# A fused perceiver layer: the opening in another order, one bound summed later, and twelve ternary chunks ahead in place of fourteen

**Trace summary.** The page is one execution under the profiler, slowest core; times in us unless marked ns, Lnnn a source line. Parts: engine busy times, 40 slices in busy tenths (PEclk is TensorE's granted clock), DMA queues, the critical chain, the costliest instruction groups (busy, mean ns, idle before and its releaser), DMA issues.

```text
span 1041.4 us, 20758 instructions
## 1 busy us (share of the span) xinstructions
PE 1009.1 (97%) x8856; PEld 778.6 (75%) x8856; DVE 676.6 (65%) x1095; ACT 496.0 (48%) x869; POOL 285.0 (27%) x145
## 2 busy tenths in 40 slices
PE   8899999999999899989899999999999999999998
PEld 7678888888998677777797444444445999999987
DVE  6434454554354478886997999999987755464601
ACT  3365455441123344542223887777889433434320
POOL 2100000000032033123424465665666322222200
PEclk9999999999999899999999999999999999999999
DMA  9322320016114523146224423323343644645431
GB/s 273 112 92 93 139 75 32 22 62 203 41 42 182 152 92 100 55 123 213 74 90 191 153 104 119 132 96 127 132 131 104 221 149 156 201 145 192 163 104 50
DMA packets 73965, 128.50 MB, mean 123 GB/s; under 512 B 5840, under 2 KB 43728, under 8 KB 73616
## 3 DMA queue, kind: packets, MB, share of 16 engines
q1 hardware_dynamic: 73872, 127.16, 36.8%
HBM read 97.52 MB, written 29.36 MB: 122 GB/s over the span
## 4 chain that ended last, share of the span: by engine, by line
PE 85%; DVE 9%; ACT 3%; issue 2%; DMA 1%; SPq 0%; POOL 0%; DVEq 0%; POOLq 0%
PE pj L853 21%; PE pj L802 21%; PE pj L451 20%; PE pj L628 10%; PE tr L421 7%; PE sc L505 2%; PE sc L528 2%; PE pj L539 1%; DVE xt_lo L1419 1%; DVE wb L1649 1%; DVE gsum L1646 1%; DVE xd L1694 1%; DMA wnat<-in_L_attn_w_qkv 1%; DVE stats L1700 1%; PE sc L438 1%
## 5 line engine op out<-in xcount | busy, mean ns | idle before, releaser
L853 PE MATMUL pj<-ternP,hsplit 128*128 128x256 bf16 x2048 | 228.1, 273 | 0.5 <-issue 0.5
L853 PEld LDWEIGHTS pj<-ternP,hsplit 128*128 128x128 f16 x2048 | 199.2, 98 | 23.2 <-issue 0.6
L376 POOL TENSOR_TENSOR wb<-wb,gscale 128x1024 bf16<-128x1024 bf16 x64 | 124.2, 1940 | 285.8 <-DVE wb L1651 285.8
L628 PE MATMUL pj<-owt,ot_hi 128*128 128x256 f16 x1024 | 171.5, 274 | 3.5 <-DVE xd L1694 3.3
L451 PE MATMUL pj<-xt_hi,wboth 128*128 128x512 f32 x512 | 162.0, 411 | 3.2 <-DVE xt_lo L1419 1.8
L802 PE MATMUL pj<-xf_hi,ternP 128*128 128x512 f16 x512 | 154.9, 379 | 0.0
L802 PE MATMUL pj<-xf_lo,ternP 128*128 128x512 f16 x512 | 154.9, 379 | 0.0
L628 PE MATMUL pj<-owt,ot_lo 128*128 128x256 f16 x512 | 140.3, 274 | 0.0
L1252 ACT ACTIVATE turned<-tr,up 128x128 bf16<-128x128 bf16 x256 | 69.6, 383 | 103.6 <-PE tr L421 103.6
L628 PEld LDWEIGHTS pj<-owt,ot_hi 128*128 128x128 f16 x1024 | 99.7, 98 | 16.3 <-DVE xd L1694 3.2
L451 PEld LDWEIGHTS pj<-xt_hi,wboth 128*128 128x128 f32 x512 | 93.4, 193 | 22.2 <-issue 2.0
(11 more groups left out here) (162 smaller groups left out, 1407.3 us busy)
## 6 DMA issues: line engine op xcount, KB each, us to landing
wf<-in_L_ffn_W_fc SPq DMA_DIRECT2D x32, 512.0 KB, 3.8
ternary_kept<-turned SPq DMA_DIRECT2D x64, 256.0 KB, 2.0
ternP<-ternary_kept SPq DMA_DIRECT2D x64, 256.0 KB, 2.8
wf<-in_L_ffn_W_proj SPq DMA_DIRECT2D x32, 512.0 KB, 4.6
xs<-in_x SPq DMA_DIRECT2D x8, 512.0 KB, 10.6
wnat<-in_L_xattn_Wq SPq DMA_DIRECT2D x8, 512.0 KB, 3.3
scan<-in_L_xattn_Wout SPq DMA_DIRECT2D x8, 512.0 KB, 5.4
scan<-in_L_attn_w_fc SPq DMA_DIRECT2D x8, 512.0 KB, 5.0
```

The costliest lines, as they stand in the source:

```text
L376: nc.gpsimd.tensor_tensor(part, part, gscale[u][:, :].unsqueeze(2).to_broadcast([P, GR, GROUP]), ALU.mult).then_inc(tern_ready, 1)
L628: last = nc.tensor.matmul(part, ot[op][:, k, i * P:(i + 1) * P], owt[pair][:, :, wp, k, :], start=(k == 0 and op == wp and i % 2 == 0), st ...
L853: last = nc.tensor.matmul(pj[s][n][:, (i % 2) * WIDE:(i % 2 + 1) * WIDE], hsplit[:, blk, part, i * P:(i + 1) * P], ternP[c // 2 % 2][:, :, ...
```

**Timings so far.**

| what | us |
|---|---|
| median of 3 runs | 1042.09 (1040.96 to 1042.35) |
| the profiled execution | 1043.18, its span 1041.4 |
| TensorE busy | 1009.1 (97%) |
| VectorE busy | 676.6 (65%) |
| ScalarE busy | 496.0 (48%) |
| GpSimd busy | 285.0 (27%) |
| second pass: products of half a pair, then a group of transposes (chain of waits, 885 to 925 us) | 6.99 and 0.45 |
| second pass: ScalarE's eight copies of one chunk (timeline at 906.64 us) | 2.18 |

**Task.**

```python
x = x + xattn(layernorm(x), ctx, Wq, Wkv, Wout)     # 16 heads; q = ln(x) @ Wq.T, k, v = split(ctx @ Wkv.T)
x = x + attn(layernorm(x), w_qkv, b_qkv, w_fc, b_fc)  # 16 query heads, one head of keys and values, causal
h = square(relu(x_n @ ternary(W_fc).T))               # x_n = layernorm(x)
x = x + rms_norm(h) @ ternary(W_proj).T

def ternary(w):                                       # groups of 64
    scale = clip(mean(abs(wg)), 1e-8); return clip(round(wg / scale), -1, 1) * scale
```

**Change tried.** In the opening, TensorE makes 52 warming transposes instead of 90 (and 8 more before the values product), and the transposes of tiles 2 to 7 move: 2 and 3 behind the values product, 4 behind the keys product, 5 to 7 between parts of the first half of the query product. ScalarE and VectorE take the tiles and weights in the matching order. The sum over partitions of the self-attention keys' and values' bounds (`bound_sums(1, 3)`) moves from the middle of the first round to its end. READY goes from 14 to 12: VectorE quantises one chunk less in the last self round and in the last whole output step, TensorE transposes two chunks less between the output projection and the start of the hidden phase, and the chunks of the later phases are made two steps later, so that in the second pass a chunk is stored and loaded in the same step of the DMA program.

```diff
--- before.py
+++ after.py
@@ -281,7 +281,7 @@
             return range(3 * (t - 1), min(3 * t, 2 * NB))
 
         turned_in = {}
-        READY = 14
+        READY = 12
         RING = 4
         PROJECTIONS = 4 * NB + 1
 
@@ -306,7 +306,6 @@
             return [owt[b // 2][:, b % 2, part] for part in range(2)]
 
         STEPS = NB
-        WARM = 90
         WHOLE = STEPS - 2
         ADDS = WHOLE + 4
         WIDE = 2 * P
@@ -382,16 +381,14 @@
                 if b > 2:
                     scale_ternary(b - 3, (b + 1) % 2)
             scale_ternary(NB - 3, 1)
-            scale_ternary(NB - 2, 0)
             pool.wait_ge(bias_wide_in, 16)
             add_bias(0)
             add_bias(1)
+            scale_ternary(NB - 2, 0)
+            add_bias(2)
             scale_ternary(NB - 1, 1)
-            add_bias(2)
-            scale_ternary(NB, 0)
-            scale_ternary(NB + 1, 1)
             add_bias(3)
-            for c in range(NB + 2, READY - 1):
+            for c in range(NB, READY - 1):
                 scale_ternary(c, c % 2)
             pool.wait_ge(ow_split, NB)
             normalise(2, xd)
@@ -535,31 +532,41 @@
                 transpose_group([vT[:, (4 * g + m) * P:(4 * g + m + 1) * P] for m in range(4)])
 
             pe.wait_ge(const_done, 2)
-            for _ in range(WARM):
-                nc.tensor.transpose(pj[0][0][:, 0:P], ident[:, :], ident[:, :])
+            def keep_clock(n):
+                for _ in range(n):
+                    nc.tensor.transpose(pj[0][0][:, 0:P], ident[:, :], ident[:, :])
+
+            keep_clock(52)
             tile_transposes(0, 0)
             tile_transposes(0, 1)
             pe.wait_ge(ctx_in, 32)
             for g in range(4):
                 (spare_group if g % 2 else transpose_group)(
                     [ctxnat[:, 2 * g + tt, k * P:(k + 1) * P] for k in range(KC) for tt in range(2)])
+            kv_weight_transposes(0)
+            keep_clock(8)
+            wait_norm()
+            project(0, [k_[:, 1] for k_ in kvt], ct, range(KC), KC)
             tile_transposes(0, 2)
             tile_transposes(0, 3)
-            kv_weight_transposes(0)
-            wait_norm()
-            project(0, [k_[:, 1] for k_ in kvt], ct, range(KC), KC)
             pe.wait_ge(wnat_in, 16)
             weight_group(0)
             weight_group(1)
+            half = groups_made()
             project(1, [k_[:, 0] for k_ in kvt], ct, range(KC), KC)
-            wait_transposed()
+            tile_transposes(0, 4)
+            wait_groups(half)
             pe.wait_ge(v_ready, 1)
-            project(0, wt[0], xt, range(KD), KD, (0,))
+            project(0, wt[0], xt, range(3), KD, (0,))
+            tile_transposes(0, 5)
+            project(0, wt[0], xt, range(3, 5), KD, (0,))
+            tile_transposes(0, 6)
+            project(0, wt[0], xt, range(5, 7), KD, (0,))
+            tile_transposes(0, 7)
+            project(0, wt[0], xt, (7,), KD, (0,))
             pe.wait_ge(wnat_in, 32)
             weight_group(0)
             weight_group(1)
-            for i in range(4, TT):
-                tile_transposes(0, i)
             wait_norm()
             project(0, wt[0], xt, range(KD), KD, (1,))
 
@@ -725,12 +732,10 @@
                 pe.wait_ge(y_added, ADDS * p + WHOLE - 1)
                 output_bank(WHOLE, 0, 0, 1)
                 if p == 1:
-                    ternary_transposes(READY - 4)
+                    ternary_transposes(READY - 2)
                 output_bank(WHOLE, 0, 2, 3, 4, 5, 6, 7)
                 output_bank(WHOLE, 1, *range(NB))
                 pe.wait_ge(y_added, ADDS * p + WHOLE)
-                if p == 1:
-                    ternary_transposes(READY - 3)
                 output_bank(WHOLE + 1, 0, 0, 1)
                 tile_transposes(p + 1, 0)
                 output_bank(WHOLE + 1, 0, 2, 3, 4, 5)
@@ -776,8 +781,6 @@
                 if attend:
                     probs_transposes(1, t - 2, 0)
                     probs_transposes(1, t - 2, 1)
-                else:
-                    bound_sums(1, 3)
                 q(3, 4)
                 if attend:
                     values_product(1, t - 2, 0, 1)
@@ -788,6 +791,7 @@
 
             pe.wait_ge(kdup_in, 16)
             self_round(1, 1, False)
+            bound_sums(1, 3)
             for t in range(2, NB):
                 self_round(t, t % 2, True)
             output_projection(1)
@@ -821,7 +825,6 @@
             tile_transposes(2, 7)
             whole = groups_made()
             hidden_product(1, first, (5, 6, 7))
-            ternary_transposes(READY - 2)
             wait_groups(whole)
             hidden_product(0, (1,))
             pe.wait_ge(y_added, 2 * ADDS)
@@ -1023,30 +1026,26 @@
                 if j < 2:
                     load_out_block(6 + j)
                 load_wf(NB + 3 + j)
-            keep_ternary(READY - 5)
-            load_wf(READY)
-            for c in range(READY - 4, READY - 2):
-                keep_ternary(c)
+            keep_ternary(READY - 3)
             sp.wait_ge(y_full, 2 * WHOLE)
             for c in range(2):
                 load_ternary(c)
-            load_wf(READY + 1)
+            keep_ternary(READY - 2)
             sp.wait_ge(bias_added, 4)
             for c in range(2, RING):
                 load_ternary(c)
             sp.wait_ge(x_added, 2)
             sp.dma_start(spill, xd[:, :, :]).then_inc(x_spilled, 16)
-            keep_ternary(READY - 2)
 
             def feed(c):
 
-                if c > 0 and (c < HB or c % 2 == 0):
+                if 0 < c < HB:
                     load_ternary(c + RING - 1)
                 made = made_in(c)
                 if made is not None:
                     load_wf(made + 2)
                     keep_ternary(made - 1)
-                if c > HB and c % 2 == 1:
+                if c >= HB:
                     load_ternary(c + RING - 1)
 
             def reload(j):
@@ -1170,16 +1169,17 @@
             norm(0, range(2))
             for g in range(4):
                 round_high(ct[0][:, :, g * 2 * P:(g + 1) * 2 * P], (KC, 2 * P), x_hi, g % 2 == 1)
-            norm(0, range(2, 4))
             kv_weight_high()
             deviations(0, 2)
             take_projection(0, vT, v_ready)
+            norm(0, (2, 3))
             weight_high(0, 0)
             weight_high(0, 1)
+            norm(0, (4,))
             deviations(0, 3)
+            norm(0, (5, 6, 7))
             weight_high(1, 0)
             weight_high(1, 1)
-            norm(0, range(4, TT))
             take_projection(1, kT, k_ready)
 
 
@@ -1287,15 +1287,12 @@
                         if b > 4:
                             to_bf16(NB + b - 4)
                     take_ternary(NB + 1)
-                    to_bf16(NB + 4)
-                    take_ternary(NB + 2)
-                    to_bf16(NB + 5)
+                    to_bf16(READY)
+                    take_ternary(READY - 2)
 
             def norm_by_quarters(n):
 
                 deviations(n, 0)
-                if n == 2:
-                    take_ternary(READY - 3)
                 deviations(n, 1)
                 norm(n, (0, 1))
                 deviations(n, 2)
@@ -1348,8 +1345,6 @@
 
 
             norm_by_quarters(2)
-            take_ternary(READY - 2)
-            to_bf16(READY)
 
             def take_hidden(c, u):
 
@@ -1602,17 +1597,19 @@
             for g in range(4):
                 part = (slice(None), slice(0, KC), slice(g * 2 * P, (g + 1) * 2 * P))
                 low_part(ct[1][part], f32(ct[0][part]), (KC, 2 * P), x_hi, xh, g % 2 == 1)
-            norm_low(0, range(2, 4))
             kv_weight_low()
-            for quarter in (2, 3):
-                first_stats(quarter)
-                moments(0, quarter)
-                inverse(0, quarter)
+            first_stats(2)
+            moments(0, 2)
+            inverse(0, 2)
+            norm_low(0, (2, 3))
             weight_low(0, 0)
             weight_low(0, 1)
+            first_stats(3)
+            moments(0, 3)
+            inverse(0, 3)
+            norm_low(0, (4, 5, 6, 7))
             weight_low(1, 0)
             weight_low(1, 1)
-            norm_low(0, range(4, TT))
 
             def cross_round(t, u, attend):
                 kv_weight_low()
@@ -1743,13 +1740,13 @@
                 out_low(p, NB - 1)
                 weight_block(3)
                 if p == 1:
-                    banks.skip(6)
+                    banks.skip(5)
                 for step in range(WHOLE):
                     add_step(step)
                     if 1 <= step < NB - 3:
                         weight_block(step + 3)
-                    if p == 1:
-                        quantise(NB - 1 + step, (step + 1) % 2, True)
+                    if p == 1 and step < WHOLE - 1:
+                        quantise(NB - 2 + step, step % 2, True)
                 last_add(0)
                 last_add(1)
                 norm_low(p + 1, (0, 1))
@@ -1777,7 +1774,8 @@
```

(4 more changed lines are left out.)

**Estimate beforehand.** The prediction took TensorE to bound the kernel, busy for 1009.1 of 1041.4 us, so its waits count. Its terms summed as 8.5 + 3 + 3 - 7 = 7.5 us gained, so 1034.5 us, from 1026 to 1043.

**After the run.** Change in run time: +0.91%.

| | us |
|---|---|
| kernel before, median of 4 runs | 1041.62 (1040.96 to 1042.35) |
| changed kernel, median of 4 runs | 1051.12 (1048.56 to 1053.77) |
| ratio | 1.0091, 95% interval 1.0063 to 1.0120 |
| profiled execution of the changed kernel, and its span | 1048.56, 1046.8 |

The change costs 9.5 us. The runs of the changed kernel also lie further apart, 5.2 us against 1.4 us.

The account below looks back on a forecast made before the run.

Parts of the forecast that it names:

- the passage: Change from the hidden phase to the second pass, where ScalarE is busy: about 3 us lost, within the 7 us.
- The opening, counted at 8.5 us: Opening: VectorE's low parts of tiles 4 to 7 follow at once, so the query product's second half starts 8.5 us sooner.
- the 38.6 that VectorE's work alone would have given: Opening: low parts of tiles 4 to 7 end at 32.99 + 0.70 + 4.89 = 38.6 us, before at 47.50.
- The bound sums, counted at 3 us: Sums of the keys' bounds waited 3.6 us for ScalarE's copy of the values; at the round's end 3 us gained.
- The output projection, counted as 3 us gained: Last output steps: one chunk fewer shortens VectorE's queue ahead of waits of 3.3 and 2.6 us; 3 us gained.
- The second pass, counted as 7 us lost: Second pass: an odd chunk's copies, store and load take about 7.4 us, half a pair 7.4; 7 us lost.
- perhaps 0.2 us in each: Second pass: a loss of perhaps 0.2 us in each of 15 pairs, more where a 1 MB reload is queued.
- The strongest way to the other side: Second pass: every pair waits about 1.2 us for ternary weights, 18 us with the passage, about 1049 us; slower overall 0.16.

**Why the prediction was wrong.**

The forecast was 1034.5 us, a gain of 7.5: 8.5 from the opening, 3 from the later bound sums, 3 in the output projection, less 7 in the second pass. The kernel became slower, 1051.12 us against 1041.62.

**The main cause is the step from fourteen to twelve chunks ahead.** Alone, in the kernel before, it took 1059.79 us against 1041.96, 17.8 us more, where the forecast counted 4 us lost (3 gained in the output projection, 7 lost in the second pass); the opening and the bound sums alone took 1033.66, 8.3 us less. The chunks arrive too late in three places: 3.4 us of the 18.1 between the profiled spans were lost before the second pass, 5.6 at the passage into it and 9.1 within it.

- *The opening, counted at 8.5 us.* Right in direction, a little large: alone it gave 6.2 us. The step that was off is that VectorE sets the end of the opening. In the trace after, TensorE first waits 2.06 us for the context, which lands only at 15.16 us; from 27.6 to 40.4 us it is TensorE's own products and transposes that follow each other without a pause; and the second half of the query product starts at 42.47 us, not at the 38.6 that VectorE's work alone would have given (47.63 before).
- *The bound sums, counted at 3 us.* Near in size, but by another way. With them on top of the opening the kernel took 2.4 us less (1033.66 against 1036.07, with runs that overlap). The wait for the values went, as forecast: 4.43 us with the opening alone, 3.56 before. But VectorE makes the scales and quantises a chunk before it masks the next scores, and it is done with this no sooner; so TensorE waits for those scores 2.63 us, and 1.63 us in a later round, 4.26 in all. The forecast had not counted this return. What was gained is the clock, which it had not counted either: from 340 to 350 us the granted clock was 0.73 with the opening alone, and 1.00 with the sums at the round's end; TensorE's busy time in the self rounds fell from 118.4 to 116.2 us. That the size came near is luck.
- *The output projection, counted as 3 us gained.* Wrong in sign: with twelve chunks alone 3.4 us were lost by the end of the hidden phase. That VectorE has one chunk fewer between the last output steps holds, and the waits of 3.3 and 2.6 us there fell to 0.4 and nothing. But the last self round quantises one chunk less too, so the chunk that the second output step transposes first is quantised only after the first addition of that projection: in the changed kernel VectorE's part ends near 483.6 us, GpSimd's scaling runs to 485.5, and TensorE waits 4.60 us, and 2.93 us at a later chunk (4.60 and 2.99 with twelve chunks alone). TensorE's place for these transposes had not moved with the work that feeds them.
- *The second pass, counted as 7 us lost.* This is the largest error. The mechanism was right and the size was not: 14.7 us (5.6 and 9.1, with twelve chunks alone). The forecast put the passage at about 3 us, and TensorE does wait 3.4 us there; what was left out is that the clock is lower behind the wait, so that the first half pair takes 9.81 us in place of 7.15. For the pairs the forecast took "perhaps 0.2 us in each" from the median durations, 2.18 + 2.1 + 2.9 us against 7.4. In the traces most pairs wait for nothing, and a few wait 0.2 to 2.3 us. Most of that time stands where the small store does not take the median: behind a reload of 1 MB and a load of 0.5 MB it lands after 3.7 to 4.9 us, and those pairs make 4.48 of the 6.69 us of these waits in the changed kernel and 4.43 of 5.40 with twelve chunks alone. With the reloads moved to where the next store has a whole pair of time the kernel took 1046.84 against 1051.12 us, and two such waits shrank from 1.56 to 0.51 us and from 1.61 to nothing. With the odd chunk transposed 3.5 us sooner instead, its store was still behind the bulk transfers, took 8.62 us, and nothing was won (1055.70).

The strongest way to the other side, as the forecast put it, was a wait of 1.2 us in every pair and 1049 us. The time came near to it, by another way: few long waits, a lower clock and 3.4 us in the output projection, not a wait in every pair.

What stays open: why the store of one chunk, near 901 us in the changed kernel, took 3.7 us with little else in the queue; it took as long at the same chunk without the output stores, and 2.06 us at the same chunk in the kernel with twelve chunks alone. Nor was the wait in the first pair or the one at the passage taken away by itself.

**What to carry to other kernels.**

A prefetch distance is worth what its worst transfer needs, not its median one: a chain that fills 7.4 of 7.43 us by medians stalled behind three of the changed kernel's four reloads, when the store lay close behind one in the queue, and the order of the issues decided whose store that was. When work is moved later, look for the consumer whose place in another engine's program did not move. When a change has separable parts, time each alone: here one part of 8.3 us gained was hidden under another of 17.8 us lost.

**What the runs showed of the hardware.**

A store of 256 KB landed 2.05 us after its issue with little ahead of it, after 3.8 to 4.0 us when a reload of 1 MB had been issued 5.0 us and a load of 0.5 MB 4.4 us before it, and after 8.6 us when they had been issued 1.5 and 1.0 us before. The Trainium skill, "DMA: Bandwidth & Descriptors", section "Queues, rings and completion order", says that on each DMA engine descriptors are consumed in ring order, though a later one may finish its write before an earlier one. The trace fits: the store landed last in both cases, at 888.6 us after the reload at 886.8 and the load at 887.9, and at 896.9 us after 894.9 and 896.2.

Waits of TensorE can cost more than their length. With twelve chunks alone, behind the wait of 3.39 us at the passage the granted clock was 0.77 over the 15 us from 802 us (the two levels are 1.2 and 2.4 GHz, so it was at the lower one for part of them), and 64 products took 9.81 us. The length of the wait alone does not tell this price. In the changed kernel and the one with earlier reloads, 64 products behind waits of 1.1 to 1.9 us within the second pass took 7.15 us, as at full clock; with twelve chunks alone they took 8.81 behind a wait of only 0.69 us. And a wait of 3.18 us in the changed kernel's self rounds, which ended at 361.50 us, left the granted clock at 1.00 from 350 to 370 us. What makes the difference is not shown here. The four runs of the changed kernel had mean granted clocks of 0.995, 0.992, 0.988 and 0.987 and times of 1048.56, 1049.95, 1052.29 and 1053.77 us, in that order; the spread of its runs goes with the clock.
